# DLRM tower on eight cores: twelve tables picked by one-hots instead of ten, and the work behind the picking put in another order

**Profile.** One profiled execution on the slowest core, in us unless ns is written; L12 is line 12 of the kernel. 1 busy time (PEld: TensorE's weight loads), 2 busy tenths in 40 slices (PEclk: granted clock), 3 DMA queues, 4 the chain that ended last, 5 costly groups with the idle time before them and its releaser, 6 DMA issues.

```text
span 84.8 us, 1397 instructions; the slowest of 8 cores (81.9 to 84.8 us)
## 1 busy us (share of the span) xinstructions
PE 70.1 (83%) x496; PEld 64.6 (76%) x496; DVE 42.7 (50%) x91; ACT 29.6 (35%) x60; POOL 51.5 (61%) x69
## 2 busy tenths in 40 slices
PE   3859999992916997999979399599697599999891
PEld 3747998991906996998969299499596499979770
DVE  3319999106999989995003305924505021850210
ACT  0639261087091099051043504503422220352011
POOL 3087898879999999998899889888900000000000
PEclk9999999999999579999999999999999956999999
DMA  0599999999967983321111121012110000000000
GB/s 1 65 301 313 302 272 332 313 294 299 346 184 140 292 258 112 117 85 52 37 60 31 31 58 35 31 39 62 31 31 0 0 0 0 0 0 8 0 0 0
DMA packets 3816, 9.61 MB, mean 113 GB/s; under 512 B 930, under 2 KB 1328, under 8 KB 3809
## 3 DMA queue, kind: packets, MB, share of 16 engines
q1 hardware_dynamic: 2365, 7.21, 26.6%
q0 software_dynamic: 1024, 2.10, 10.3%
q10 hardware_dynamic: 420, 0.21, 1.0%
HBM read 9.52 MB, written 0.00 MB: 112 GB/s over the span
## 4 chain that ended last, share of the span: by engine, by line
PE 68%; DVE 10%; ACT 10%; issue 5%; DMA 4%; SPq 0%; DVEq 0%; ACTq 0%
PE p_gram L320 20%; PE p_out L358 9%; PE p_out L267 8%; PE p_out L271 7%; PE p_out L272 6%; DVE onehot L595 5%; PE p_out L388 4%; PE p_gram L376 4%; DMA ids_raw<-picked_ids 4%; ACT tab_high L492 3%; PE p_out L345 2%; PE p_gram L246 2%; PE p_tr L301 2%; ACT xt L496 2%; ACT grams L461 2%
## 5 line engine op out<-in xcount | busy, mean ns | idle before, releaser
L237 POOL DMA_INDIRECT rows<-tbl,idx x32 | 37.3, 1166 | 8.3 <-issue 5.7
L271 PE MATMUL p_out<-onehot,tab_high 128*128 128x256 f32 x64 | 17.5, 308 | 4.6 <-DVE tab_low L602 4.2
L320 PE MATMUL p_gram<-xt 128*128 128x104 f32 x128 | 16.8, 294 | 2.8 <-ACT xt L453 2.2
L595 DVE TENSOR_SCALAR onehot<-ids_all,small 128x512 fp32r<-128x512 f16 x40 | 18.3, 531 | 1.5 <-ACT ids_all L480 1.5
L320 PEld LDWEIGHTS p_gram<-xt 128*128 128x128 f32 x128 | 16.2, 209 | 3.5 <-issue 3.4
L271 PEld LDWEIGHTS p_out<-onehot,tab_high 128*128 128x128 f32 x64 | 13.1, 204 | 5.3 <-issue 5.2
L272 PE MATMUL p_out<-onehot,tab_low 128*128 128x256 f32 x64 | 16.7, 295 | 0.0
L461 DVE COPY grams<-p_gram 32x208 f32<-32x208 f32 x16 | 6.0, 377 | 19.6 <-PE p_gram L320 19.5
L236 POOL MEMSET spacer<- 32x512 f16 x24 | 13.5, 562 | 1.0
L272 PEld LDWEIGHTS p_out<-onehot,tab_low 128*128 128x128 f32 x64 | 13.2, 206 | 0.0
L602 DVE TENSOR_TENSOR tab_low<-tab_raw,tab_high 128x1024 fp32r<-128x1024 f32 x8 | 9.5, 1218 | 4.9 <-ACT tab_high L492 4.9
(11 more groups left out here) (46 smaller groups left out, 46.3 us busy)
## 6 DMA issues: line engine op xcount, KB each, us to landing
tab_raw<-picked SPq DMA_DIRECT2D x10, 512.0 KB, 10.4
rows<-tbl,idx POOLq DMA_INDIRECT x32, 5.5
wd_raw<-w_dense SPq DMA_DIRECT2D x1, 512.0 KB, 15.2
w2s<-w SPq DMA_DIRECT2D x1, 512.0 KB, 14.3
w_tri_s<-w_pairs SPq DMA_DIRECT2D x1, 208.0 KB
w_tri_s<-w_pairs SPq DMA_DIRECT2D x1, 176.0 KB
w_tri_s<-w_pairs SPq DMA_DIRECT2D x1, 140.0 KB
w_tri_s<-w_pairs SPq DMA_DIRECT2D x1, 136.0 KB
```

The source lines that it names most:

```text
L237: pool.indirect_dma_start(rows[:, share, n, :], None, tables[n], bass.IndirectOffsetOnAxis(idx[:, share, n:n + 1], 0)).then_inc(gathered[s ...
L271: first = nc.tensor.matmul(to, tab_high[:, n % HIGH_RING, k, :], hot, start=(k == 0), stop=False)
L320: last = nc.tensor.matmul(p_gram[:, n % 2, q, 0:QUAD * COLS], four.rearrange("p s f -> p (s f)"), four[:, :, 1:1 + COLS], start=True, stop ...
L595: nc.vector.tensor_scalar(onehot[:, i % HOT_RING, :, k, :], ids_all[:, 2 * i:2 * i + 2, :], small[:, C_ROWS + k:C_ROWS + k + 1], None, ALU ...
```

**Old kernel.**

| | us |
|---|---|
| time, median of 3 (85.42 to 86.23) | 85.84 |
| the profiled execution's own time | 86.49 |
| its span on the slowest core (core 5) | 84.8 |
| spans of the eight cores | 81.9 to 84.8 |
| PE busy | 70.1 (83%) |
| Pool busy | 51.5 (61%) |
| DVE busy | 42.7 (50%) |
| ACT busy | 29.6 (35%) |

**Computes.**

```python
e = jnp.stack([tbl_f[ids[:, f]] for f in range(26)], axis=1)          # 26 tables, rows of 128 floats
combined = jnp.concatenate([dense[:, None, :], e], axis=1)            # [2048, 27, 128]
interactions = jnp.einsum('bfd,bgd->bfg', combined, combined)         # a gram matrix of each sample
z = jnp.concatenate([dense, interactions[:, iu, ju]], axis=1)         # iu, ju = triu_indices(27, k=1)
h = jnp.concatenate([z, dense], axis=1)                               # 607 wide
h = jnp.maximum(h @ W_top1 + b_top1, 0.0)                             # 512
h = jnp.maximum(h @ W_top2 + b_top2, 0.0)                             # 256
y = h @ W_top3                                                        # 1
```

**Change tried.** Two tables of 1250 rows (10 parts) join the picked ones, as a sixth pair, so that there are 28 gathers instead of 32. A third table goes uncut. From the fourth cut table on, except the last, ACT copies the high part to PSUM and DVE subtracts it from there; the last low part is made in two halves. Pool waits, before gathers 4 to 25, until DVE has made twice as many one-hots. In grams, a matmul takes two samples (units 0 to 5) or one (units 6 and 7), writing to their own 64 or 32 partitions, and there are four PSUM places for units instead of two; units 6 and 7 are copied out whole by one engine each. The dense part of layer 1 is done for both tiles at once and ahead, ACT does half of the packing, and layers 1 and 2 are split by blocks and put between other work. Seven spacers are left of twenty-four, and two of nine later warm-up matmuls.

```diff
-PICKED = [1, 4, 5, 8, 10, 14, 15, 17, 19, 20]
+PICKED = [1, 4, 5, 8, 10, 14, 15, 17, 19, 20, 3, 7]
 GATHERED = [f for f in range(NUM_TABLES) if f not in PICKED]
 N = len(PICKED)
 PAIRS = N // 2
-PICK_ROWS = ROWS[PICKED[0]]
-PARTS = -(-PICK_ROWS // P)
-assert N % 2 == 0 and all(ROWS[f] == PICK_ROWS for f in PICKED)
-UNCUT = [0, 8]
+PARTS_OF = [-(-ROWS[f] // P) for f in PICKED]
+PARTS, SMALL_PARTS = max(PARTS_OF), min(PARTS_OF)
+assert N % 2 == 0 and all(PARTS_OF[u] == PARTS_OF[u + 1] for u in range(0, N, 2))
+assert set(PARTS_OF) == {PARTS, SMALL_PARTS}
+UNCUT = [0, 4, 8]
 CUT = [u for u in range(N) if u not in UNCUT]
+COPIED_FROM = 3
+COPY_RING = 2
 HOT_RING = 2
-HIGH_RING, LOW_RING, RAW_RING = 4, 3, 8
+HIGH_RING, LOW_RING, RAW_RING = 3, 3, 7
...
-GROUP_CUTS = [0, 3, 6, 8]
+GROUP_CUTS = [0, 3, 6, 7]
 GROUPS = len(GROUP_CUTS) - 1
 assert GROUP_CUTS[-1] == len(JOINED) and all(len(two) == 2 for two in JOINED)
+ALONE_FROM = 6
...
-WARM_UP = [5, 9]
+WD_BEHIND = N - 1
+WARM_UP = [5, 2]
 SPACER = 512
-SPACED_FROM = 1
+SPACED_FROM = 3
 SPACERS = (SHARES - SPACED_FROM) * len(JOINED)
 QUARTERS = 4
+PACED_FROM = 4
+PACE = 2
...
+        COPY_PARTS = 8
+        p_high = p_gram[:].rearrange("p c (k q) s -> p c k (q s)", k=COPY_PARTS)
+        p_unit = p_gram[:].rearrange("p c (b q) s -> p (c b) (q s)", b=2)
+        GRAM_RING = 4
         p_l2 = [[p_gram[:, 0, 4 * b + c, :] for b in range(L2_BLOCKS)] for c in range(TILES)]
         p_y = [p_gram[0:1, 0, TILES + c, :] for c in range(TILES)]
+        p_l1 = [[p_out[:, m // 2, (m % 2 * TILES + c) * P:(m % 2 * TILES + c + 1) * P] for m in range(L1_BLOCKS)]
+                for c in range(TILES)]
...
+        def takes_gram(by, n):
+            return n < ALONE_FROM or by == ("dve" if n % 2 else "act")
+        def gram_count(by, n):
+            return sum(takes_gram(by, m) for m in range(n + 1))
...
+                    gather = share * len(JOINED) + n
+                    if PACED_FROM <= gather <= sum(PARTS_OF[::2]) // PACE:
+                        pool.wait_ge(onehot_ready, PACE * gather)
                     if share >= SPACED_FROM:
                         at, quarter = divmod((share - SPACED_FROM) * len(JOINED) + n, QUARTERS)
...
+                    if u == CUT[-1] and k == parts // 2:
+                        first._wait_ge(tab_lows, len(CUT) + 1)
...
             def gram(n):
-                if n >= 2:
-                    for taken in gram_taken.values():
-                        pe.wait_ge(taken, n - 1)
+                if n >= GRAM_RING:
+                    wait_gram_taken(n - GRAM_RING)
                 for q in range(UNIT_QUADS):
-                    at = (n * UNIT_QUADS + q) * QUAD
-                    four = xt[:, at:at + QUAD, :]
-                    last = nc.tensor.matmul(p_gram[:, n % 2, q, 0:QUAD * COLS],
-                                            four.rearrange("p s f -> p (s f)"), four[:, :, 1:1 + COLS],
-                                            start=True, stop=True)
+                    at = q * POSITIONS if n >= ALONE_FROM else q * 2 * POSITIONS
+                    count = 1 if n >= ALONE_FROM else 2
+                    for s in range(0, QUAD, count):
+                        first = (n * UNIT_QUADS + q) * QUAD + s
+                        some = xt[:, first:first + count, :]
+                        last = nc.tensor.matmul(p_unit[32 * s:32 * (s + count), n % GRAM_RING, at:at + count * COLS],
+                                                some.rearrange("p s f -> p (s f)"), some[:, :, 1:1 + COLS],
+                                                start=True, stop=True)
                 last.then_inc(gram_ready, 1)
...
-            def layer1_dense(c):
-                if c == 0:
-                    pe.wait_ge(pair_taken, PAIRS)
+            def layer1_dense(m):
+                if m % 2 == 0:
+                    pe.wait_ge(pair_taken, PAIRS - 1 + m // 2)
+                if m == 0:
                     pe.wait_ge(wd_added, 1)
-                else:
-                    for taken in h1_taken.values():
-                        pe.wait_ge(taken, c)
-                for m in range(L1_BLOCKS):
-                    nc.tensor.matmul(p_out[:, m // 2, (m % 2) * P:(m % 2 + 1) * P], wd[:, m * P:(m + 1) * P],
-                                     dense_t[:, c * P:(c + 1) * P], start=(m % 2 == 0), stop=False,
-                                     skip_group_check=True)
-            def layer1(c):
-                if c == 0:
+                nc.tensor.matmul(p_out[:, m // 2, m % 2 * ROWS_PER_CORE:(m % 2 + 1) * ROWS_PER_CORE],
+                                 wd[:, m * P:(m + 1) * P], dense_t[:], start=(m % 2 == 0), stop=False,
+                                 skip_group_check=True)
...
-            transpose("ids", 0)
+            transpose("ids", 4)
+            transpose("ids", 5)
             warm_up(WARM_UP[1])
+            transpose("top", 0)
             pick(0)
             pick(1)
             pe.wait_ge(consts_loaded, 16)
-            transpose("top", 0)
             transpose("dense", 0)
             pick(2)
             pick(3)
             transpose(0, 0)
             pick(4)
+            pick(5)
             transpose(0, 1)
-            pick(5)
+            pick(6)
             transpose(0, 2)
-            pick(6)
             pick(7)
+            pick(8)
             transpose(1, 0)
-            pick(8)
             pick(9)
             transpose(1, 1)
+            pick(10)
+            transpose(1, 2)
+            pick(11)
+            layer1_dense(0)
+            layer1_dense(1)
+            transpose(2, 0)
             pe.wait_ge(ids_ready, IN_GRAMS)
             pe.wait_ge(pair_taken, PAIRS)
             wait_share_taken(0)
             gram(0)
             gram(1)
-            transpose(1, 2)
+            transpose(2, 1)
+            transpose(2, 2)
             wait_share_taken(1)
             gram(2)
             gram(3)
-            transpose(2, 0)
-            transpose(2, 1)
-            transpose(2, 2)
-            layer1_dense(0)
             wait_share_taken(2)
             gram(4)
             gram(5)
+            layer1_dense(2)
             transpose_z(0, 0)
             transpose_z(0, 1)
-            layer1(0)
+            layer1_dense(3)
+            layer1(0, 0)
             transpose(3, 0)
             transpose(3, 1)
+            layer1(0, 1)
             transpose(3, 2)
+            layer1(0, 2)
             wait_share_taken(3)
             gram(6)
             gram(7)
-            layer1_dense(1)
-            layer2(0)
+            layer1(0, 3)
+            layer2(0, 0)
+            layer2(0, 1)
             transpose_z(1, 0)
             transpose_z(1, 1)
+            layer2(0, 2)
+            layer2(0, 3)
+            layer1(1, 0)
+            layer1(1, 1)
             layer3(0)
-            layer1(1)
-            layer2(1)
+            layer1(1, 2)
+            layer1(1, 3)
+            for m in range(L1_BLOCKS):
+                layer2(1, m)
             layer3(1)
...
         def take_gram(copy, by, n):
+            assert takes_gram(by, n)
             tile, at = divmod(n, UNITS)
             at *= UNIT_QUADS
+            if n >= ALONE_FROM:
+                copy(grams[:, tile, :, at:at + UNIT_QUADS],
+                     p_unit[:, n % GRAM_RING, 0:UNIT_QUADS * POSITIONS].rearrange("p (q f) -> p f q", f=POSITIONS)[:, 0:COLS, :]
+                     )._wait_ge(gram_ready, n + 1).then_inc(gram_taken[by], 1)
+                return
             for s in (0, 1) if by == "act" else (2, 3):
                 last = copy(grams[32 * s:32 * s + 32, tile, :, at:at + UNIT_QUADS],
-                            p_gram[32 * s:32 * s + 32, n % 2, :, s * COLS:(s + 1) * COLS]
-                            .rearrange("p q f -> p f q"))
+                            p_unit[32 * s:32 * s + 32, n % GRAM_RING, :].rearrange("p (q f) -> p f q", f=2 * POSITIONS)
+                            [:, s % 2 * COLS:(s % 2 + 1) * COLS, :])
                 if s % 2 == 0:
                     last._wait_ge(gram_ready, n + 1)
             last.then_inc(gram_taken[by], 1)
...
+            def copy_high(n):
+                if n >= COPIED_FROM + COPY_RING:
+                    act.wait_ge(tab_lows, n - COPY_RING + 1)
+                copy(p_high[:, n % COPY_RING, :, :], tab_high[:, n % HIGH_RING, 0:COPY_PARTS, :].bitcast(fp32)
+                     )._wait_ge(tab_highs, n + 1).then_inc(tab_copies, 1)
...
             def cut_low(n):
                 if n >= LOW_RING:
                     dve.wait_ge(picked_out, CUT[n - LOW_RING] + 1)
-                nc.vector.tensor_tensor(tab_low[:, n % LOW_RING, :, :], tab_raw[:, CUT[n] % RAW_RING, :, :],
-                                        tab_high[:, n % HIGH_RING, :, :].bitcast(fp32), ALU.subtract
-                                        )._wait_ge(tab_highs, n + 1).then_inc(tab_lows, 1)
+                parts = PARTS_OF[CUT[n]]
+                if COPIED_FROM <= n < len(CUT) - 1:
```

(125 more changed lines are left out.)

105 lines of the change are left out of this document (59 added, 46 removed).

**Estimate beforehand.** Two stretches of about 42 us bound the kernel: DVE-bound picking, then grams with layers. +2 picking, -3 waits, -2.5 other work, -0.8 clock, +1 grams, -1 layers: -4.3 us, giving 81.5 us, range 79.0 to 84.5.

**Effect.** The edit saved 6.6% of the run time.

The changed kernel took 80.64 us (79.63 to 81.76, 3 runs) against 85.84 (85.42 to 86.23): 0.934 of the kernel before, with a 95% interval of 0.916 to 0.951. A second timing gave 80.40 against 86.08, 0.932 (0.920 to 0.943).

The account below looks back on a forecast made before the run.

Parts of the forecast that it names:

- 0.06 us a record for 64 columns: Gram matmuls: set by weight load, estimated 0.06 us with twice the records, against 0.12 us for 128 columns.
- 0.04 for 32: Gram matmuls of single samples, 32 weight columns: about 0.04 us a record, +0.5 us a unit.
- no gain for units 0 to 5: Grams of units 0 to 5: records at 0.06 us but twice as many, so no change.
- 1 us of loss for the last two: Grams of the single-sample units: +0.5 us a unit, +1 us in the sum.
- 0.8 us for the clock: Last gram units: 5.42 us at the lower granted clock against 3.8; half the difference counted back, -0.8 us.
- 3 for waits: Between gram units: 2.2 and 1.5 us waits for transposed rows mostly go, by earlier transposes and gathers; -3 us.
- 2.5 for dense matmuls, copies and packing that leave the path: Behind picking: dense matmuls, gram copies, packing leave, some 2 us; last units' copies shrink; -2.5 us other work.
- 1 for layers in waits: Behind picking: layers now fill waits, -1 us.
- the last pair out 1.5 to 2 us later, near 44.5: Picking: one-hots and low parts add 6.4 us, reordering wins back most of DVE's 4.9 us waiting; +2 in sum.
- 22.9: Picking, DVE: forty one-hots in 18.3 us become fifty in 22.9 us.
- its 4.9 us of waiting for high parts: Picking, DVE: reordered casts and low parts should win back most of its 4.9 us of waiting.
- The way to the other side: Grams: narrow record costs 0.08 us, adding 10 us in all, ending near 91 us; slower by over 1% 0.08.

**Why the prediction was right in total and wrong in its terms.**

The prediction was 81.5 us, range 79.0 to 84.5, and 80.64 came. Two effects were off by several us each and partly cancelled, so that the total fits so well is in part luck.

**The main cause: grams whose matmuls run side by side.** I took the time of a gram matmul to be that of loading its weight columns, in sequence: 0.06 us a record for 64 columns and 0.04 for 32, so no gain for units 0 to 5 and 1 us of loss for the last two. (By that 0.04 the two last units would have lost 0.66 us each, 1.3 and not 1.) For one matmul at a time the size for 64 columns was right: with both matmuls of a quad writing to the same 64 partitions a record measured 0.061 us, and the kernel took 84.55 us. The 0.04 was never measured. What I missed is that matmuls that write to different partitions overlap: with the second writing to partitions 64 to 127 a record costs 0.033 us, and with single samples in four bands of 32 partitions 0.011. The four pairs of units fell from 16.8 us (3.80, 3.80, 3.78 and 5.42) to 7.5 us on an undisturbed core (2.08, 3.94 for two, 1.45), a gain of 9.3, of which about 1.6 is the lower granted clock in the last pair before (0.69 on average from 66.9 to 72.4 us). Where I had 1 us of loss and 0.8 us for the clock, this was most of the result: with the four-sample grams put back in the changed kernel it took 84.43 us instead of 80.40, 0.985 of the kernel before instead of 0.932, and an undisturbed core needed 34.5 us behind picking instead of 28.1. The Trainium skill, "TensorEngine Tiling (Array Packing)", section "Key Properties", has it that different tiles can execute weight loads and matmuls in parallel, and its "Performance Considerations" names two such tiles for 64 columns and four for 32. The trace agrees for two: 0.061 / 0.033 = 1.8. For four only the 0.011 is measured, and no run has 32 columns in one band to set beside it. By that section the grams would have been forecast to gain.

**Most of the grams' gain needs the reordered work.** The new grams alone in the kernel before took 85.68 us against 86.28, ranges overlapping, though PE's records of grams fell from 16.8 to 9.3 us on core 5. On the die that did not stand still the cores spanned 79.3 us on average instead of 82.9, and PE now waited 1.2 to 4.7 us for gathered rows. On the other die counts from PE reached ACT and DVE late in the grams, and PE's two waits on core 5 grew from 2.2 and 1.5 us to 3.3 and 3.8. The reordering alone (the changed kernel with the old grams) gave a ratio of 0.985, hardly clear of noise. Together they gave 0.93.

**The other terms behind picking** were near the mark. At a granted clock of 1.000 a core of the kernel before takes 40.6 us from the last pair's copy to its end (43.61 to 84.2), and one of the changed kernel with the old grams 34.5: 6.1 us less. I had 6.5 for the same: 3 for waits, 2.5 for dense matmuls, copies and packing that leave the path, and 1 for layers in waits. The waits, as I had them mostly gone, gave all of their 3.7 us, because the transposes sit in picking and the gathers are four fewer and mostly earlier; that leaves 2.4 for the rest. The layers in waits gave nothing: from the last gram to the last matmul's copy it is 11.0 us before (72.33 to 83.37) and 11.0 after (64.49 to 75.52). The split layers fill the time of turning and packing, but the four blocks of tile 1 still follow each other.

**Picking: right on one die, too low on the other.** I had the last pair out 1.5 to 2 us later, near 44.5. On cores 4 to 7 it is copied from 42.8 to 43.7 us, against 41.4 to 43.6 before: two more tables cost 0.7 us on core 5, since DVE's one-hots came cheaper (21.1 us for fifty, not 22.9) and its 4.9 us of waiting for high parts became 3.7 there. On cores 0 to 3 it is 46.0 to 47.8 us, since ACT and DVE waited 3 to 5 us, from about 27.5, for counts from PE, which itself nearly stopped at 30 us. Those cores set the time, and the prediction has no such term. Of the slowest core's 84.8 to 77.0 us, an undisturbed core would have made 84.8 to 71.4: the standstill took back some 5.6 us of span. It moves with the gathers. Without Pool's waits for one-hots it lasted up to 18.3 us on one die and the kernel took 93.47 us; with gathers held back in picking, and the seven spacers left out, picking was not delayed, but PE nearly stopped from 48 to 57 us in the grams, where the gathers then ran, and the kernel took 86.38 us. So the pacing in the change, which I gave no price at all, bounds a loss: when PE stops, one-hots stop and gathers stop, and on all four cores the engines went on at most 2.4 us after the last one. That the pause ends the stop is my reading; without pacing two of four cores went on while gathers were still issued. Shown is that the loss changes its place and size with the gathers' times, on one die of the two. Not shown is how a gather holds up PE, whether their spacing matters more than their place (the kernel before, with a spacer before each gather from the second share on, has no such die), why the other die is spared, or why the same gathers went unpunished before 27 us. It was one and the same die in every profiled execution on a chip, and the traces of its cores lack a fifth to a third of the records of semaphore updates that the others have, so that the recording may have a part in it.

**The low parts from PSUM** didn't shorten DVE's work: 1217 ns for a low part against 1222 from SBUF. What they did for Pool's gathers stands at the end.

**The way to the other side** that I named, a narrow matmul at 0.08 us and 91 us in all, lay far off: the record costs 0.033.

**What to carry to other kernels.**

Where a matmul's weight columns are few, split it so that each part writes to its own 32 or 64 partitions: the parts run side by side, and 64 columns in two bands cost half of what they cost in one. But look at what feeds PE before you count the gain: here 7.5 us saved in a core's grams became 2 to 4 us of span until transposes and gathers came earlier, and next to nothing on the slowest core. And read the spans of all cores, by die: the slowest core can owe its time to a stall that the others lack, and then what the stall moves with, here the time and the spacing of the gathers, is what to try next.

**What the runs showed of the hardware.**

- Matmuls with outputs in different partition bands overlap: 64 records of 64 weight and 52 moving columns in 2.08 us in two bands, 3.91 us in one; 128 records of 32 and 26 columns in 1.45 us in four bands. All at a granted clock of 1.00.
- On the cores of one die PE can nearly stop while indirect gathers are issued: down to one recorded matmul in 1.4 to 2.9 us, at a granted clock of 1.00 at its start; ACT and DVE go on only 3 to 18 us after PE's records show the work done (18.3 us of waiting at worst), and its records of matmuls just before look as if nothing was wrong. On one chip it was cores 0 to 3 in every profiled execution, on the other cores 4 to 7, and these cores' traces lack a part of the semaphore updates (873 to 948 on record where the others have 1283 to 1291).
- A gather's issue on Pool took 0.94 or 0.95 us beside low parts with one operand in PSUM (at 21.77, 25.47 and 27.93 us on core 1), and 1.97 and 2.28 us beside ones with both in SBUF (at 14.75 and 44.50). Over the eight cores of that execution, of 44 gathers issued mainly beside a low part with an operand in PSUM none took over 1.22 us; of 30 beside a DVE instruction with two operands in SBUF 13 took over 1.5 us, up to 2.3; and so did 9 of 110 beside one-hots. From the changed kernel's timeline of Pool on core 1:

```profile
14.75 1.97 POOL L284 DMA_INDIRECT rows<-tbl,idx  x1 [0.65 <-issue]
...
25.47 0.95 POOL L284 DMA_INDIRECT rows<-tbl,idx  x1 [0.27 <-issue]
...
27.93 0.94 POOL L284 DMA_INDIRECT rows<-tbl,idx  x1 [0.27 <-issue]
...
44.50 2.28 POOL L284 DMA_INDIRECT rows<-tbl,idx  x1 [0.16 <-issue]
```

The Trainium skill, "SBUF — State Buffer", section "Who interferes with whom", says that a DVE instruction with two SBUF inputs contends with a GpSimd instruction that reads SBUF, and that one with at most one SBUF input doesn't, outside DVE's modes that use two ports. These counts agree with it, though 17 of the 30 gathers beside two operands in SBUF took no longer than 1.5 us.
